# Twelve extra 128-column products on TensorE in each piece of a chunked recurrence

### What is the reference?

```python
def step(S, inp):
    qt, kt, vt, at, gft = inp
    bs1 = jnp.einsum('bhk,bhkv->bhv', kt, S)
    S1 = S + at[..., :, None] * bs1[..., None, :]
    S2 = jnp.exp(gft)[..., None] * S1
    bs2 = jnp.einsum('bhk,bhkv->bhv', kt, S2)
    S3 = S2 + at[..., :, None] * bs2[..., None, :] + kt[..., :, None] * vt[..., None, :]
    o = jnp.einsum('bhk,bhkv->bhv', qt, S3)
    return (S3, o)
...
_, o = jax.lax.scan(step, S0, (q, k, v, a, log_f))   # time first
z = jnp.zeros_like(o)
out3 = jnp.stack([z, z, o], axis=2).reshape(B, 3 * N, H, HD)
out = out3[:, -N:].reshape(B, N, D) * gate
out = layernorm(out) * ln_w
x + out @ Wout + ffn(xn)
```

### What was edited?

A 128x128 tile of ones is made once. Twelve times in each piece that advances the state TensorE multiplies the identity by it, into columns 384 to 511 of a bank of psY, psM or psD, columns that no product writes and nothing reads: three times with the Y products, twice ahead of the maps, seven times with the products of the item that is made (these seven only where an item is made).

```diff
+    wide = sb("wide", [P, P])
...
-            for t in (lmask, qmask, cmask):
+            for t in (lmask, qmask, cmask, wide):
                 link(pool.memset(t[:], 1.0))
...
+            def fill(bank):
+
+                nc.tensor.matmul(bank[:, 512 - P:512], ident[:], wide[:], start=True, stop=True)
...
@@ y_products, ahead of the loop over u
+                        fill(psY)
@@ map_products, where first == 0
                             pe.wait_ge(m_read, jo * 2 + half + 1 + 1)
                             settle(pe, passed_pe)
+                            fill(psM)
@@ product_part
+                        if out:
+                            fill(psD)
                         last = products(first, n)
```

### Where does the old version spend its time?

How to read it: one execution, slowest core, us unless ns; L and a number is a source line. 1 busy time by engine, 2 the same in 40 slices (tenths; PEclk the granted TensorE clock), 3 DMA queues, 4 the chain that set the end, 5 groups by cost and what they waited for, 6 DMA issues and landing times. The chain is left out here.

```text
span 4508.4 us, 221725 instructions
## 1 busy us (share of the span) xinstructions
PE 3675.8 (82%) x96612; PEld 2640.4 (59%) x96612; DVE 2478.2 (55%) x4413; ACT 1930.4 (43%) x4724; POOL 643.1 (14%) x321
## 2 busy tenths in 40 slices
PE   5999399998329998999899999888888888877454
PEld 2444144443327777787777877766776767665222
DVE  3555334343596575575575675876876867100333
ACT  3666255554214434334434434544454544333342
POOL 3666345464100000000000000000000000000000
PEclk9999699998555555555555555989998988676677
DMA  2333323232434443344444444554554654222221
GB/s 73 114 114 120 116 76 121 88 114 97 154 109 146 141 159 135 133 159 146 141 152 138 161 149 148 181 174 157 190 179 155 195 165 151 76 76 59 87 83 40
DMA packets 341603, 583.18 MB, mean 129 GB/s; under 512 B 96612, under 2 KB 182544, under 8 KB 341329
## 3 DMA queue, kind: packets, MB, share of 16 engines
q1 hardware_dynamic: 338261, 574.66, 38.4%
q10 hardware_dynamic: 3068, 5.59, 0.3%
HBM read 278.86 MB, written 267.74 MB: 121 GB/s over the span
## 5 line engine op out<-in xcount | busy, mean ns | idle before, releaser
L1188 PE MATMUL c_psP<-c_scur,c_mb 64*32 64x32 f32 (+1 forms) x24832 | 935.0, 216 | 239.3 <-ACT c_scur L927 158.2
L927 ACT ACTIVATE c_scur<-c_psP 128x64 f32<-128x64 f32 x2047 | 453.5, 222 | 1306.2 <-PE c_psP L1188 1292.1
L1188 PEld LDWEIGHTS c_psP<-c_scur,c_mb 64*32 64x32 f32 (+1 forms) x24832 | 680.5, 121 | 381.8 <-issue 277.8
L1208 PE MATMUL c_psD<-c_lqx,c_rr 32*32 32x32 f32 (+1 forms) x16384 | 513.2, 233 | 194.9 <-DVEq L1095 166.9
L1241 PEld LDWEIGHTS c_psM<-c_ysb,c_ld 32*64 32x64 f32 x16384 | 478.6, 185 | 132.1 <-issue 71.7
L1208 PEld LDWEIGHTS c_psD<-c_lqx,c_rr 32*32 32x32 f32 x16384 | 392.5, 131 | 250.2 <-issue 207.3
L1241 PE MATMUL c_psM<-c_ysb,c_ld 32*64 32x32 f32 (+1 forms) x16384 | 523.7, 265 | 0.3 <-issue 0.3
L1208 PE MATMUL c_psC<-c_lqx,c_r 32*32 32x16 f32 (+1 forms) x16384 | 471.3, 203 | 1.4 <-issue 1.4
L769 DVE TENSOR_TENSOR c_tmp<-c_tl 128x120 f32<-128x120 f32 (+14 forms) x480 | 408.1, 850 | 56.2 <-DVE c_rec L1114 42.2
L907 POOL COPY c_save<-c_save 128x64 f32<-128x64 f32 x34 | 12.6, 369 | 2980.8 <-ACTq L934 2978.0
L1208 PEld LDWEIGHTS c_psC<-c_lqx,c_r 32*32 32x32 f32 x16384 | 422.9, 137 | 1.9 <-issue 1.5
(11 more groups left out here) (284 smaller groups left out, 5789.3 us busy)
## 6 DMA issues: line engine op xcount, KB each, us to landing
lv_scr<-c_lv SPq DMA_DIRECT2D x128, 512.0 KB, 5.6
c_ld<-lv_scr SPq DMA_DIRECT2D x128, 512.0 KB
rec_scr<-c_rec SPq DMA_DIRECT2D x128, 384.0 KB, 3.0
c_rc<-rec_scr SPq DMA_DIRECT2D x128, 384.0 KB, 3.6
c_src<-src_scr SPq DMA_DIRECT2D x64, 656.0 KB, 6.1
c_src<-src_scr SPq DMA_DIRECT2D x64, 528.0 KB, 5.9
c_tt<-c_ttr SPq DMA_DIRECT2D x128, 256.0 KB, 2.7
gq_scr<-c_gq SPq DMA_DIRECT2D x64, 384.0 KB, 6.3
```

Source lines behind the costliest of these rows:

```text
L927: act.activation(scur[:, (k + 1) % 2], psP[:, 0:2 * HD], ACT.Copy).then_inc(s_done, 1)
L1188: last = nc.tensor.matmul(psP[side.start:side.start + w, y:y + HD], mb[side, k, h // 2, m0:m0 + w], scur[side, k % 2, h // 2 * HD:(h // 2 ...
L1208: last = nc.tensor.matmul(ps[r, o:o + n], rr[k][r, u], lqx[r, u, x:x + n], start=True, stop=True)
```

### How long did it take before?

| | |
|---|---|
| median of 3 runs | 4512.14 us |
| profiled execution, own time | 4510.08 us |
| its span | 4508.4 us |
| PE busy | 3675.8 us (82%) |
| DVE busy | 2478.2 us (55%) |
| ACT busy | 1930.4 us (43%) |
| mean granted clock | 0.744 |

### What was expected?

The prediction took TensorE at its low clock to bound the first 64 state-applying pieces. It summed 4512 - 220 (64 pieces) + 35 (48 pieces) - 10 (last 16) to about 4315 us, range 4200 to 4480 us.

### What happened to the run time?

The kernel now needs 15.8% more time.

The kernel takes 5229.35 us (median of 4 runs, 5224.89 to 5240.3) against 4515.39 us (4 runs): a ratio of 1.158, 95% interval 1.155 to 1.161, slower by 714 us. The time lies far outside the forecast range and on the other side of it.

What follows compares the result with a forecast made beforehand.

Steps and rivals of the forecast that it cites:

- The step that TensorE itself sets the pace of the pieces without outputs: First 64 state-applying pieces: TensorE, busy 368 of 400 us at granted clock 0.53, sets their pace itself.
- The step that twelve wide products, spread over the piece, lift the clock: Pieces without outputs: twelve full-array products each lift the clock from 0.53, cutting a piece from 19.75 to 16.3 us.
- The price of 0.44 us for 128 columns, or 0.23 us at the high clock: Each added product, scaled from wider matmuls by columns; twelve cost 5.3 us or 2.8 us per piece.
- The step that a part of the products hides under ScalarE's read of the state: Between two advances: part of the 2.8 us of products hides; the 48 pieces already at 0.92 pay about 0.7 us each.
- The last 16 pieces were to gain 10 us: Last 16 of the 128 state-applying pieces: a gain of some 10 us.
- The sum: Piece without outputs: 16.1 us at the high clock, about 2 us less for narrower matmuls, plus unhidden products: 16.3 us.
- where I had 220: The 64 pieces without outputs: 3.4 us saved in each, 220 us in all.
- the 195 us that I had the stages gain: All stages together: 220 us saved in 64 pieces, 35 us paid in 48, 10 us gained in the last 16.
- The way to the other side that I named: Products too sparse to lift the clock: 64 pieces pay about 4 us, 48 pay 1.2 us; slower by over 0.5%, chance 0.20.

### Why was the prediction wrong?

**The measured cause.** 1424 f32 products of 128x128 weights went one by one between 32-row products, on the engine that sets the pace. Each took 0.72 us at the low clock and 0.42 us at the high one, and the clock did not rise: it stayed 0.53 of full speed in the 64 pieces without outputs. Those pieces lost 512 us, the 48 pieces with outputs 163 us, the last 16 pieces 51 us: 726 of the 730 us by which the span grew. Some 36 of the 512 us are five long waits of TensorE for "issue" that the kernel before did not have.

**The step that TensorE itself sets the pace of the pieces without outputs: right.** Of 0.72 us per product 0.67 us arrived in the time of that stage.

**The step that twelve wide products, spread over the piece, lift the clock: wrong, and the largest miss.** I had seen the clock rise in rows of 80 transposes of 128x128, and in a stage with wider products, and took wide work as such for the reason. With each product issued three times in a row the clock did rise, to 0.98, and that stage ran 222 us shorter than with one each. With the twelve put in one row it rose within the row and fell after it, mean 0.70, and the kernel took 4824.92 us. So the clock does answer to these products, but did not to twelve single ones a piece set between narrow products. With 8 columns in place of 128 the pieces with outputs lost their clock as well, 0.92 to 0.67, although none of the kernel's own work was taken away; with 128 columns they held 0.93. The spread that I counted as a merit ("no long stretch is without one") worked against it. That the engine was busy 378 of 400 us by the profile gave no sign of it either.

**The price of 0.44 us for 128 columns, or 0.23 us at the high clock: wrong.** I scaled a group of four f32 products of 32x64 weights to a full-array product by columns alone, and so priced no weight load. It cost 0.72 and 0.42 us. With 8 columns instead of 128 it still cost 0.52 us, and a bf16 one of 8 columns 0.12 us, so the dear part beside the columns is, by the records, the pair of f32 128x128 weight loads: 0.50 us against 0.10 us for the one bf16 load. With one product of 32x32 weights in place of each full one an item without outputs was 27 us shorter, 0.28 us a product. An estimate fits this: rows of f32 transposes go at 0.21 us each at the low clock (0.85 us per four), which bounds a load; one exposed load of 0.21, two streams of 0.21 and 0.08 for the change make 0.71 us, and with no stream to speak of two loads and 0.08 make 0.50 us. The 0.08 us is chosen to fit, and no run measured it.

**The step that a part of the products hides under ScalarE's read of the state: wrong in size.** TensorE waited for the state only 50 us over the 64 pieces before, 0.8 us a piece, against 8.6 us of added products; 46 us of that went, and 41 us of waits for issue came. In the pieces with outputs a third hid (0.28 of 0.42 us was paid), not three quarters: I had 0.7 us a piece, it was 3.4 us. The last 16 pieces were to gain 10 us, for which I gave no working; they lost 51 us.

**The sum.** It does not come out as written. 16.1 us for a piece at the high clock, less 2 us for its narrower matmuls, plus 2.8 us of products, less a hidden part of "about as much again", makes 14.9 us if that part is 2 us; 16.3 us leaves 0.6 us to hide. The piece without added products, 14.1 us in this sum, agrees with the 13.5 us of the run with triple products.

**The forecast failed even given the clock.** With three products in place of each one, and the clock at 0.98, a piece took 23.9 us, of which 12 x 0.87 us were those products, which leaves 13.5 us. Twelve single ones at 0.42 us would make 18.5 us, an estimate, against 19.75 before: 77 us saved in 64 pieces, where I had 220. With 163 and 51 us lost in the other stages that is about 4650 us, still slower. The run with triple products also waited longer for issue in that stage, 115 against 28 us; without this the estimate is about 4560 us, slower too. So the clock alone did not turn the sign. Between the 195 us that I had the stages gain and the 726 us that they lost lie 921 us: by this estimate 589 us for the clock that stayed, and 332 us for products that cost more and hid less than I had put down. In a version with four 32x32 products in place of each full one, an item whose clock had risen to 0.90 took 171 us, where the same item took 181 us before at 0.53.

**The way to the other side that I named** (the clock stays, 4820 us) had the right cause and less than half the size: it had 4 us per piece at the low level, and it was 8.0 us, with 1.2 us at the high level where it was 3.4 us.

### What carries over to other kernels?

A product that is added to raise TensorE's clock must be priced by a row of its own shape and type, alone between neighbours: its weight load may cost more than its columns, and if TensorE already sets the pace, nearly all of it is paid. Whether it lifts the clock depended here on how such work was grouped, so try it in one row or in groups and look at the granted clock before the time, and work out first what the stage would take at the high clock with the extra load: here that was 18.5 us against 19.75 us a piece, too little to pay for the stages that already had the clock. A cost scaled by columns leaves out the weight load, which a product standing alone may not hide.

### What was not expected of the hardware?

- f32 products of 128x128 weights with 8 columns made the kernel slower (5303.25 us) than those with 128 columns (5229.35 us): they cost 0.52 instead of 0.72 us each, but the pieces with outputs lost their clock, 0.92 to 0.67.
- A bf16 product of 8 columns on the full array between 32-row products costs 0.12 us. With 1424 of them the kernel took 57 us more (4574.7 against 4517.76 us): the first fourteen items lost 102 us, and the last two gained 35 us with the clock at 0.86 instead of 0.68.
- Three times the added work ran a stage in 1707 us that took 1929 us with one time, since the clock went from 0.53 to 0.98.
- 96 added matmuls and their loads per piece took the instruction queue from 83 packets to 775 and TensorE's waits for issue to 63 us in one item; 24 took it to 137 packets, and the same 24 in one row to 92.
- A row of f32 transposes does raise the clock. After the change, in the row between two items, the same four transposes cost 0.85 us at first and 0.45 us some 2 us later (start to start), and the granted clock reads 0.50 from 2310 to 2312 us and 1.00 from 2314 to 2316 us:

```profile
2310.80 1.06 PE L1280 MATMUL c_psY<-ident,c_tl 128*128 128x128 f32 x4
2311.65 1.59 PE L1280 MATMUL c_psD<-ident,c_tl 128*128 128x128 f32 x8
2313.08 0.61 PE L1280 MATMUL c_psC<-ident,c_tl 128*128 128x128 f32 x4
2313.53 0.61 PE L1280 MATMUL c_psY<-ident,c_tl 128*128 128x128 f32 x4
```

The Trainium skill, "TensorE: Matmul & The Clock Gate", section "Part 4: PE-mode transpose", says that the full clock doesn't engage for the transpose mode; in this case's trace it does, and the measurement decides.
